# A selective-scan language model tower: all scans begin with zero, and GpSimd adds the carried state to the first token of a segment

### What does this kernel compute?

```python
dts, Bs, Cs = jnp.split(x_dbl, [R_, R_ + N_], axis=2)
delta = jax.nn.softplus(dts + dt_b[None, :, :, None])

def step(h, inp):
    dt, ut, bt, ct = inp
    h = jnp.exp(dt[..., None] * A) * h + (dt * ut)[..., None] * bt[:, :, None, :]
    y = jnp.einsum('bkdn,bkn->bkd', h, ct)
    return (h, y)
h0 = jnp.zeros((Bb, K_, DI_, N_), jnp.float32)
_, ysT = jax.lax.scan(step, h0, (dT, uT, BsT, CsT))
out_y = jnp.moveaxis(ysT, 0, -1) + Dvec[None, :, :, None] * xs
y = out_y[:, 0] + jnp.flip(out_y[:, 1], axis=-1)
```

### Which lines change?

ScalarE's copies to `carry` go. Instead it writes once for each segment with a carried state the 16 decays of its first token to a new tile `a0` (128x16). GpSimd multiplies `a0` by the last h of the segment before and adds the product to b of the first token, in place, in two halves of 8 states: the half of states 8 to 15 after its product 0 of the segment itself, the half of states 0 to 7 after its product 4 of the segment before. The `initial` of every scan is the constant 0.0.

```diff
+            def carry_on(s, h):
+                ns = slice(h * NH, (h + 1) * NH)
+                at = carries(s, h)
+                pool.wait_ge(scan_done, (s - 1) * N + NH * (h + 1))
+                pool.wait_ge(a0_ready, (at + 1) // 2)
+                pool.tensor_tensor(carry[:, ns], a0[:, ns], hb[:, (s - 1) % 2, ns, last(s)], ALU.mult
+                                   ).then_inc(carry_scaled, 1)
+                b = hb[:, s % 2, ns, first(s)]
+                pool.wait_ge(carry_scaled, at)
+                pool.wait_ge(b_copied, copied(s, 2 * h + 1, 4))
+                pool.tensor_tensor(b, b, carry[:, ns], ALU.add).then_inc(carried, 1)
 ...
                 for j in range(NP):
                     pair(s, j)
+                    if j == 0 and s % CQ != 0:
+                        carry_on(s, 1)
+                    if j == 4 and (s + 1) % CQ != 0:
+                        carry_on(s + 1, 0)
                     if j == (3 if s == 0 else 2) and s + 2 < NSEG:
                         gained(s + 2)
...
-            def carry_on(s, h):
-                act.wait_ge(scan_done, s * N + NH * (h + 1))
-                act.activation(carry[:, h * NH:(h + 1) * NH], hb[:, s % 2, h * NH:(h + 1) * NH, last(s + 1)], ACT.Copy
-                               ).then_inc(carried, 1)
+            def first_decay(s):
+                k = segment(s)[1]
+                act.wait_ge(x_delta, s + 1)
+                opt_ge(act, carry_scaled, carries(s, 0) - 1, carries(s, 0) > 1)
+                act.activation(a0[:], na[:, k * N:(k + 1) * N], ACT.Exp, scale=dl[:, s % 3, first(s):first(s) + 1]
+                               ).then_inc(a0_ready, 1)
...
-                    if n == 0 and s % CQ != 0:
-                        carry_on(s - 1, 1)
                     if n == 9 and (s + 1) % CQ != 0:
-                        carry_on(s, 0)
+                        first_decay(s + 1)
...
-                initial = 0.0 if s % CQ == 0 else carry[:, n:n + 1]
                 dve.wait_ge(a_ready, st + 1)
                 h = way(hb[:, s % 2, n, :])
-                dve.tensor_tensor_scan(h, way(ps[:, AB + st % NA, :]), h, initial, ALU.mult, ALU.add
+                dve.tensor_tensor_scan(h, way(ps[:, AB + st % NA, :]), h, 0.0, ALU.mult, ALU.add
                                        ).then_inc(scan_done, 1)
```

More of the change, by code:

```diff
@@ L178, in bass_lm_tower @@
         carry = sb("carry", [DI, N])
+        a0 = sb("a0", [DI, N])
         NBIG = 2 * N * HC + NPV * 2 * HC + NCR * CN * HC
@@ L277, in bass_lm_tower @@
             "b_t_saved", "b_t_brought", "b_t_copied", "b_diag_gpsimd"))
-        c_ready, c_copied, carried = sem("c_rows"), sem("c_rows_copied"), sem("carried")
+        c_ready, c_copied = sem("c_rows"), sem("c_rows_copied")
+        a0_ready, carry_scaled, carried = sem("first_decay"), sem("carry_scaled"), sem("carried")
         c_stored = [sem(f"c_stored{q}") for q in range(Q)]
@@ L374, in tokens, with first @@
             return slice(q * HC, (q + 1) * HC)
+        def first(s):
+            return 0 if segment(s)[1] == 0 else HC - 1
         def last(s):
-            return HC - 1 if segment(s)[1] == 0 else 0
+            return HC - 1 - first(s)
         def cbn(name, rows=128):
```

### What does the profiler show before the change?

The page is one execution under the profiler, slowest core; times in us unless marked ns, Lnnn a source line. Parts: engine busy times, 40 slices in busy tenths (PEclk is TensorE's granted clock), DMA queues, the critical chain, the costliest instruction groups (busy, mean ns, idle before and its releaser), DMA issues.

```text
span 487.8 us, 7003 instructions
## 1 busy us (share of the span) xinstructions
PE 450.0 (92%) x2300; PEld 221.3 (45%) x2300; DVE 434.7 (89%) x503; ACT 386.1 (79%) x712; POOL 361.4 (74%) x197
## 2 busy tenths in 40 slices
PE   3693779999999999999999999999999999999996
PEld 3551344444444444444444454444444443465655
DVE  7998586999999999999999999999999999647654
ACT  3384588999999989899998999998999897844530
POOL 0344167889999999898898989999999997744100
PEclk9997779999999999999999999999999999999999
DMA  8504724364445554454555555655445456354201
GB/s 270 175 1 163 284 93 172 125 221 173 184 172 206 192 207 173 173 211 179 233 197 206 200 194 200 263 206 179 181 193 215 187 200 211 111 180 132 71 9 40
DMA packets 24146, 85.16 MB, mean 175 GB/s; under 512 B 3629, under 2 KB 13998, under 8 KB 15662
## 3 DMA queue, kind: packets, MB, share of 16 engines
q1 hardware_dynamic: 22082, 81.31, 46.2%
q0 software_dynamic: 1152, 3.15, 2.1%
q10 hardware_dynamic: 876, 0.26, 0.3%
HBM read 80.90 MB, written 3.80 MB: 174 GB/s over the span
## 4 chain that ended last, share of the span: by engine, by line
PE 58%; DVE 23%; ACT 8%; POOL 6%; issue 3%; DMA 1%; SPq 0%; POOLq 0%; DVEq 0%; ACTq 0%
PE ps L1371 28%; DVE big L1041 12%; PE ps L1350 10%; POOL big L511 6%; PE ps L1448 6%; ACT big L648 5%; ACT ps L664 2%; DVE bd L1017 2%; DVE big L850 2%; PE ps L1266 2%; PE ps L1305 1%; PE ps L1457 1%; PE ps L1389 1%; DMA big<-tokrow 1%; PE ps L1380 1%
## 5 line engine op out<-in xcount | busy, mean ns | idle before, releaser
L511 POOL TENSOR_TENSOR big<-big 128x1024 f32<-128x1024 f32 x128 | 301.1, 2366 | 37.0 <-DVE big L1041 33.3
L1371 PE MATMUL ps<-big,cf 128*128 128x512 f32 x512 | 242.1, 606 | 4.3 <-POOL big L511 4.3
L1041 DVE TENSOR_TENSOR_SCAN big<-ps,carry,big 128x512 f32<-128x512 f32 x192 | 233.6, 1266 | 5.2 <-ACT ps L664 4.5
L664 ACT ACTIVATE ps<-dl,na 128x512 f32<-128x512 f32 x256 | 177.9, 701 | 13.7 <-DVE big L1041 11.9
L648 ACT ACTIVATE big<-ps 128x512 f32<-128x512 f32 x252 | 139.2, 597 | 20.1 <-PE ps L1350 19.4
L1371 PEld LDWEIGHTS ps<-big,cf 128*128 128x128 f32 x512 | 91.4, 190 | 121.2 <-issue 96.0
L1350 PE MATMUL ps<-bd,dut 32*128 32x256 f32 x1024 | 76.2, 413 | 8.0 <-ACT big L648 3.2
L1041 DVE TENSOR_TENSOR_SCAN big<-ps,big 128x512 f32<-128x512 f32 x64 | 74.6, 1208 | 5.8 <-ACT ps L664 5.0
L1350 PEld LDWEIGHTS ps<-bd,dut 32*128 32x128 f32 x1024 | 48.0, 191 | 57.1 <-ACT big L648 27.8
L1017 DVE TENSOR_TENSOR bd<-ps,cf 128x512 f32<-128x512 f32 x50 | 32.1, 671 | 1.6 <-PE ps L1350 1.6
L501 POOL TENSOR_TENSOR du<-dl,u 128x512 f32<-128x512 f32 x15 | 19.1, 1272 | 14.4 <-DVE dl L1002 14.4
(11 more groups left out here) (188 smaller groups left out, 359.5 us busy)
## 6 DMA issues: line engine op xcount, KB each, us to landing
big<-crow SPq DMA_DIRECT2D x64, 1024.0 KB, 4.7
big<-wsum SPq DMA_DIRECT2D x24, 128.0 KB, 2.1
big<-wsum POOLq DMA_DIRECT2D x24, 128.0 KB, 2.4
big<-tokrow SPq DMA_DIRECT2D x2, 1024.0 KB, 6.6
big<-wr SPq DMA_DIRECT2D x1, 2048.0 KB, 11.4
wsum<-big SPq DMA_DIRECT2D x1, 2048.0 KB, 7.6
wes<-wsum SPq DMA_DIRECT2D x16, 128.0 KB, 4.0
h_t<-z SPq DMA_DIRECT2D x8, 128.0 KB, 2.2
```

What stands on the lines that cost most here:

```text
L511: pool.tensor_tensor(pv[:, at % NPV], hb[:, s % 2, 2 * j:2 * j + 2, :], cr[:, blk % NCR, n:n + 2, :], ALU.mult).then_inc(p_done, 1)
L664: act.activation(ps[:, AB + st % NA, :], dl[:, s % 3, :], ACT.Exp, scale=na[:, k * N + n:k * N + n + 1]).then_inc(a_ready, 1)
L1041: dve.tensor_tensor_scan(h, way(ps[:, AB + st % NA, :]), h, initial, ALU.mult, ALU.add).then_inc(scan_done, 1)
L1371: pe.matmul(ps[:, YB, :], con("cen128"), pv[:, at % NPV, w, :], start=False, stop=stop).then_inc(sum_done, 1)
```

### How fast was the old version?

| | |
|---|---|
| median of 3 runs | 492.16 us (490.73 to 492.80) |
| the profiled execution | 489.43 us, its span 487.8 us |
| mean granted TensorE clock in the profile | 0.979 |
| DVE busy | 434.7 us (89%), of which the scans 233.6 + 74.6 us |
| ACT busy | 386.1 us (79%) |
| POOL busy | 361.4 us (74%), of which the products with C 301.1 us |
| PE busy | 450.0 us (92%) |

### Faster or slower?

Change in run time: +1.0%.

The changed kernel took 496.35 us (median of 7 runs, 493.89 to 496.90) beside 490.73 us for the kernel before on the same chip: a ratio of 1.0101, with a 95% interval of 1.0069 to 1.0132. It is slower by about 1%, where 489.6 us was predicted (2.6 us less than the 492.16 us that the first three runs of the kernel before had given). The profiled execution took 496.35 us, its span 494.7 us.

What follows compares the result with a forecast made beforehand. VectorE, TensorE, ScalarE and GpSimd were held nearly level, binding in turn. GpSimd's work left 1.2 us from six segments, plus 1.2 from the rest and a little: about 2.5 off 492.16, so 489.6 us (486.0 to 493.8).

Steps and rivals of the forecast that it cites:

- the sum: Whole kernel: gains from shorter scans, less GpSimd's added work, taken from 492.16 us to reach 489.6 us.
- a little: End of the kernel: a small gain, given no size, within the expected total of about 2.5 us.
- The ceiling: Scan stage: scans fall from 1266 to 1208 ns, 58 ns for each of 192, at most 11.1 us gained.
- the share that comes through: Twelve changed segments: 0.64 us gained in about six, 0.2 us in the others, together 5 us before GpSimd's added work.
- GpSimd's part: Each segment: four operations of about 0.2 us, about 1 us with waits; GpSimd then needs 21.9 us, above VectorE's 21.42.
- ScalarE's saving: Each segment: two small copies traded for one small exponential, some 0.2 us saved, said to matter little.
- The way to the other side: Scan stage: GpSimd operations cost 0.35 us, TensorE waits, twelve segments lose 0.2 us each, 494.6 us; chance of slower 0.19.

### Why was the prediction wrong?

The prediction was 489.6 us, 2.6 us less than the 492.16 us it started from; measured was 496.35 us against 490.73, a ratio of 1.0101 (1.0069 to 1.0132).

**The main cause was not in the sum at all: a second reader of the signal `carried`.** The signal says that the last state h of a segment has been read, so that its room may be written. The sum had only "a little" to gain at the end. But in the last segment ScalarE's first square of the normalisation waits for that signal. While ScalarE made the copies itself, the wait was met by its own earlier instruction. The change hands the signal to GpSimd, behind product 0 of that segment, which itself waits for two scans. ScalarE stood for 3.7 us there, VectorE for 3.2 us behind it, TensorE's mean granted clock in the segment was 0.94 instead of 1.00, and the segment took 28.32 us instead of 25.41. With only this wait split, so that the square waits for the half whose room it writes, the segment took 25.23 us and the kernel 493.30 us: 3.05 us of the loss. The prediction weighed the waits on the scans and on GpSimd's products and not all the waits on the signal that moved. With the wait out of the way the kernel still took 0.3% more than the kernel before (493.30 us beside 491.32), so a second step failed as well, the next one.

**The ceiling was right, the share that comes through was not.** A scan did fall from 1266 to 1208 ns, 11 us in all. The prediction took from segment 12, which started from zero before and lasted 21.42 us beside 22.06 for its neighbour, that 0.64 us a segment would arrive in six segments and 0.2 us, as in segment 8, in the other six, 5 us in all before GpSimd's part. With a zero start for all scans and nothing else changed, segments 1 to 13 fell from 290.67 to 289.45 us: 1.2 us. Ten of these thirteen changed their scans. In five of them (1, 5, 6, 7 and 9) TensorE had been busy to within 0.05 us of the segment's length, so half and half was a fair reading; those five fell by 0.7 us together, 0.13 us each where 0.2 was set. The other five fell by 1.7 us together, 0.34 us each and not 0.64. And the three that had started from zero before grew by 1.2 us together, segment 12 from 21.42 to 21.90 us, which the sum had at nothing. That a single short segment between long ones lives on what TensorE has in hand from them fits these numbers, but was not shown by itself. That TensorE's list held the gain back was shown by leaving out half of its adds: the same zero start then brought 7.5 us (287.89 to 280.44), and 5.0 us against 1.5 us over the segments in which all had full clock. The profile before shows TensorE busy for 21.54 of 22.06 us in segment 11, which leaves 0.52 us and not 0.64. The page "Perfetto Trace Analysis" of the Trainium skill, in "Identifying the Most-Contended Engine", warns that matmul busy share is a poor measure of how near TensorE is to its limit. Here that share told of the five full segments, but the 0.52 us left in segment 11 was not to be had: with the zero start it took 21.92 us with TensorE busy for 21.39. The weight loads, busy for 45% of the span, told nothing of it. The chain of waits of the zero-start kernel did, with over 70% on TensorE's two lines around that segment.

**GpSimd's part was sized right, and it ate what the scans brought.** Each small operation took about 208 ns (0.2 predicted). A multiplication, an addition and the next product start 0.28 and 0.16 us apart, so a half costs 0.44 us and a segment 0.88 us, near the 1 us of the prediction; the Trainium skill, page "Perfetto Trace Analysis", section "GPSIMD Engine Instruction", advises to time this engine by such spacing, and here it gives about the same as the durations. Over segments 1 to 13 this work, net of what ScalarE was spared, cost 1.5 us with zero-start scans (289.45 to 290.97) and 1.6 us with the old ones (290.67 to 292.25). So it ate what the scans brought, and a little more. ScalarE's saving was smaller than the 0.2 us of the prediction, as the exponential of the first decays takes 312 ns and the two copies it replaces took 212 ns each; no experiment separates it.

**The way to the other side that the prediction named was that GpSimd's products come late, TensorE waits for them, and each of twelve segments is 0.2 us longer than before, 2.4 us in all (494.6 us).** It is in the traces, but smaller: around segment 11 the chain of waits runs over GpSimd's products for 30% of the time, against 7% with the zero start alone, and segments 1 to 13 came out 0.3 us longer than before (290.67 to 290.96), 1.5 us longer than with the zero start alone. It also reckoned with 22.4 us of work for GpSimd in a segment, where its own four operations of 0.35 us on top of 20.92 us give 22.3 us; the trace has 21.2 to 21.7 us. That the time rose and this rival had said so is no hit for it: the last segment's wait was the greater part.

**What is left over.** Between the medians lie 5.6 us: the wait 3.05, GpSimd's work 1.5 and the scans -1.2 over segments 1 to 13 make 3.35. Of the other 2.3 us, 1.2 go with TensorE's clock around segment 0, since runs of like mean clock differ by 4.4 us and not by 5.6: the mean clock was in the lower group in six of the seven runs of the changed kernel, and in 19 of 38 of the kernel before. Two variants with the same instructions up to the end of segment 0 had it in 7 of 10 and in 3 of 10 runs; in the one trace of each, segment 0 took 33.61 us with the lower clock and 31.21 us with the higher. Whether the change makes the lower clock likelier stays open; it acts on no instruction ahead of 78.7 us, and the clock was down before 44 us. In the traces, segment 14 took 0.6 us more (20.21 to 20.82) and the part behind the last scan 0.3 us, which nearly covers the rest. With the zero start alone segment 14 already took 20.48 us; beyond that these were not taken apart.

### What carries over to other kernels?

When the engine that gives a signal changes, list every wait on that signal, also those in the prologue and the tail: a wait that the giver itself had met for free can become a real one, and here that single line cost 3 of 5.6 us. When several engines are level, one segment in which an engine had less to do is no measure of what all such segments would take, since it may live on its neighbours' slack; the cheap test is to make that engine's work small everywhere and see what is then left. Work moved to an engine that is idle for 5% of the time was not free here: about 0.88 us of it in a segment cost 1.5 us over thirteen segments, and 4.1 us once TensorE no longer held the pace. And before two medians that lie 1% apart are compared, look whether their runs had the same mean clock: here the two groups of the kernel before lie 2.1 us apart.

### What did the runs show of the hardware that had not been expected?

- A scan of 512 elements with a per-partition start read from a tile took 1266 ns, with a constant start 1208 ns, with every other operand the same.
- A GpSimd operation on 8 elements per partition took 208 ns, and no more where it wrote elements 2 KB apart (209 ns) than where it wrote to a dense tile (208 ns).
- The same instructions came with two courses of the clock in the first 72 us: 0.72 or 0.58 in the mean of 36 to 72 us, with 31.21 and 33.61 us for segment 0. The runs of the kernel before fell into two groups of mean clock, 2.1 us apart in the whole time (490.10 and 492.18 us).
- With half of the adds TensorE was busy for 15.4 us of the 22 us of segment 11, and not 21.5. Its granted clock was 1.00 there but 0.92 in segments 2 and 3 and 0.85 in segment 12, and the mean of a run fell to between 0.935 and 0.958.
- One wait near the end of the stage cost clock as well: with TensorE busy for 2.07 of 4 us the clock of the next 4 us was 0.61, and 0.94 over the whole last segment, against 1.00 without the wait.
